# Messages of a graph layer sorted by one-hot products and split by edge direction

## The chip, the cores and the metric

The kernel runs on one core of one Trainium2 chip. The metric is the device time of one launch in microseconds; less is better. Before the change it is 2216.47 us, the median of three runs (2215.49 to 2220.41).

## The reference, cut to what matters

```python
def gnn(input, heads, tails, rel, W_self, b_self, W_rel, b_rel):      # N = 625, D = 512, R = 8, E = 10000
    h_self = input @ W_self.T + b_self
    H_all = jnp.einsum('rod,nd->rno', W_rel, input) + b_rel[:, None, :]   # 16 tables of 625 x 512
    msg_to_heads = H_all[rel, tails]
    msg_to_tails = H_all[rel + R, heads]
    agg = segment_sum(msg_to_heads, heads, N) + segment_sum(msg_to_tails, tails, N)
    return relu(h_self + agg)
x = x + gnn(layernorm(x), src, dst, edge_type_8, ...)
x = x + ffn(layernorm(x)[None], ...)[0]
```

Every edge sends a row of one of tables 0 to 7 to its head and a row of one of tables 8 to 15 to its tail: 20000 messages of 512 numbers, of which each of the 625 nodes sums its own. The second part, ffn, is an attention over 128 heads in 8 groups; it is left as it is by the change and takes most of the time.

## The kernel before

All of it is one program with an order written out by hand for each engine: SP issues the plain DMAs, POOL (GpSimd) the indirect ones, and semaphores tie the engines together. The 625 nodes are 5 row blocks of 125. Products are made to single precision out of a high and a low part of either factor, so `three` issues three matmuls for one; ACT makes the high part and DVE the low part by a subtraction (helpers `hi` and `lo`, lines 609 and 790; every such operation has that one line).

*Tables.* `table(r, i, k)` on TensorE makes table r, block by block, in PSUM banks 0 to 4, each block 4 x 3 matmuls of 512 columns (lines 1152 to 1154). Table 16 is the self product; it stays in the banks as the start of the sum. `drain_table` on DVE adds the bias (line 824), SP writes `hout` to `h_table` in DRAM and loads the weights of table r + 2 (`wr_raw`, 1 MB) as soon as those of table r are split. The tables run in a hardware loop over pairs.

*Order of the messages.* A message goes to tile (node block first, then place) so that each tile of 128 messages serves one block. POOL derives for each of the 125 x 160 messages the block it belongs to (`inb`); TensorE makes column sums (line 1174) and ranks (lines 1200 and 1201); DVE turns them into a slot number. Then POOL scatters the pair (table row, place in block) of each message to `slots` in DRAM, 160 indirect DMAs of 125 pairs (line 521), beside the tables. SP reads `slots` back to `srt` once all have landed.

*Messages.* When all tables are saved and `srt` is in, POOL gathers 161 tiles of 128 rows of 512 numbers (line 536, 256 KB each) into 8 buffers; ACT and DVE split each (`msg_h`, `msg_l`), DVE makes a one-hot of the places (`hot`, line 883), and TensorE adds `hot` times the rows to the block's bank, which `tile_block` names (lines 1223 and 1224; the bank number is loaded to a register for 8 tiles at once). Halfway `keys_weights` (line 1232) is put in. Then the bias of the self product, x1 (line 899), a layer norm, the small products of the ffn (to about 610 us), and 32 attention units.

## Time and profile before

| | us |
|---|---|
| median of three runs | 2216.47 |
| the profiled execution | 2214.34 |
| span of its profile | 2212.6 |
| TensorE busy | 2045.7 (92%) |
| POOL busy | 1100.3 (50%) |
| scatters, L521 x160, busy | 209.4 |
| gathers, L536 x161, busy | 158.5 |

The profile is of one execution, 1.7 us shorter in span than its device time. Times in the rows below are us from the start of the span. Matmuls are pipelined, so what one costs is read from the distance between starts, not from its length. A row of the timeline gives start, length, engine, line, operation and tiles, and in brackets how long the engine was idle before and what ended that.

### The profile page before, as it was taken

To read this page: it belongs to the slowest core of one execution; us is meant where nothing else is said; L and a number is where in the kernel's file an instruction comes from. 1 tells how busy PE (TensorE), PEld (TensorE's weight loads), DVE (VectorE), ACT (ScalarE), POOL (GpSimd) and SP (SyncE) were. 2 spreads that over 40 slices of the span, in tenths; PEclk is the share of its full clock that TensorE was granted. 3 is DMA by queue.
4 is the path that set the end of the run, shared out by engine and by line. 5 is a ranking of instruction groups with operands and counts; after the bars stand their busy time and mean duration, and the time that the engine had idled before them with its cause. 6 is when DMAs were issued, how large, how long until landed. Compare 5 with 4: busy or idle time off the path is not lost.

```text
span 2212.6 us, 35072 instructions
## 1 busy us (share of the span) xinstructions
PE 2045.7 (92%) x12346; PEld 1879.9 (85%) x12347; DVE 1231.6 (56%) x2301; ACT 704.5 (32%) x1006; POOL 1100.3 (50%) x1019
## 2 busy tenths in 40 slices
PE   6999917788779999999999999999999999999997
PEld 5777713343679999999999999999999999999995
DVE  5333306776455655566655556665556566555665
ACT  1111104453133333333333333333333333333343
POOL 3877777775054444444444445443444444444434
PEclk9999965675789999999999999999999999999999
DMA  6555527775012111112211211211111121121121
GB/s 207 181 175 162 159 44 245 206 205 163 21 65 99 65 61 74 66 60 75 84 64 60 79 60 60 98 64 60 67 73 60 68 91 64 60 79 61 43 82 46
DMA packets 57193, 208.07 MB, mean 94 GB/s; under 512 B 11360, under 2 KB 15744, under 8 KB 42050
## 3 DMA queue, kind: packets, MB, share of 16 engines
q1 hardware_dynamic: 39154, 165.00, 20.5%
q0 software_dynamic: 18000, 42.56, 7.5%
q8 instruction: 23, 0.38, 0.1%
q14 instruction: 16, 0.13, 0.0%
HBM read 183.94 MB, written 23.42 MB: 94 GB/s over the span
## 4 chain that ended last, share of the span: by engine, by line
PE 71%; POOL 11%; DMA 6%; issue 5%; DVE 5%; ACT 1%; SPq 0%; DVEq 0%; ACTq 0%; POOLq 0%
PE ps L1152 21%; PE ps L1154 20%; PE ps L1153 20%; POOL slots L521 9%; DMA msg<-h_table,srt 5%; PE ps L1326 5%; PE ps L1379 3%; POOL msg L536 1%; DVE msg_l L790 1%; ACT msg_h L609 1%; DMA wr_raw<-in_w_rel_t 1%; DVE ht_l L790 0%; DVE w_l L1098 0%; PE ps L1286 0%; PE ps L1299 0%
## 5 line engine op out<-in xcount | busy, mean ns | idle before, releaser
L1152 PE MATMUL ps<-z_h,w_h 128*128 128x314 f32 x2048 | 641.1, 313 | 3.8 <-DVE acc L1009 3.8
L1154 PE MATMUL ps<-z_h,w_l 128*128 128x314 f32 x2048 | 630.0, 308 | 0.0
L1153 PE MATMUL ps<-z_l,w_h 128*128 128x314 f32 x2048 | 627.6, 306 | 0.0
L544 POOL TENSOR_TENSOR w_l<-w_raw,w_h 128x512 fp32r<-128x512 f32 x256 | 334.9, 1335 | 224.2 <-ACT w_h L609 219.9
L1152 PEld LDWEIGHTS ps<-z_h,w_h 128*128 128x128 f32 x2048 | 386.4, 189 | 5.9 <-DVE acc L1009 4.0
L1153 PEld LDWEIGHTS ps<-z_l,w_h 128*128 128x128 f32 x2048 | 387.2, 189 | 0.2
L1154 PEld LDWEIGHTS ps<-z_h,w_l 128*128 128x128 f32 x2048 | 385.8, 188 | 0.0
L571 POOL TENSOR_TENSOR prob<-prob,srec 125x400 f32<-125x400 f32 x160 | 136.5, 853 | 486.9 <-DVE srec L1032 486.9
L1009 DVE TENSOR_TENSOR acc<-acc,ps 128x314 f32<-128x314 f32 x512 | 239.4, 478 | 124.5 <-PE ps L1154 124.4
L588 POOL TENSOR_TENSOR zacc<-zacc,zsq 128x628 f32<-128x628 f32 x128 | 197.2, 1541 | 134.8 <-ACT zsq L724 134.8
L699 ACT ACTIVATE prob<-prob 125x400 f32<-125x400 f32 x160 | 86.0, 537 | 528.4 <-DVE prob L1028 528.4
L521 POOL DMA_INDIRECT slots<-pk,slot x160 | 209.4, 1309 | 83.1 <-issue 83.1
L1152 PE MATMUL ps<-p_h,xn_h 128*125 128x400 f32 x640 | 229.5, 359 | 2.2 <-DVE p_l L790 2.2
L1043 DVE SCALAR_TENSOR_TENSOR z_l<-ps,g1u,z_h 128x628 fp32r<-128x628 f32 x128 | 111.6, 872 | 208.8 <-ACT zsq L724 208.8
L1154 PE MATMUL ps<-p_h,xn_l 128*125 128x400 f32 x640 | 222.2, 347 | 0.0
L1153 PE MATMUL ps<-p_l,xn_h 128*125 128x400 f32 x640 | 221.7, 346 | 0.0
L1223 PEld LDWEIGHTS ps<-msg_h,hot 128*125 128x125 f32 x161 | 41.4, 257 | 176.3 <-issue 175.5
L1223 PE MATMUL ps<-msg_h,hot 128*125 128x512 f32 x161 | 111.1, 690 | 85.9 <-DVE hot L883 80.1
L536 POOL DMA_INDIRECT msg<-h_table,srt x161 | 158.5, 985 | 53.4 <-issue 25.0
L720 ACT ACTIVATE z_h<-ps,g1u 128x628 fp32r<-128x628 f32 x128 | 100.5, 785 | 251.9 <-PE ps L1154 251.9
L1023 DVE TENSOR_TENSOR prob<-ps,brow 125x400 f32<-125x400 f32 x160 | 91.9, 574 | 117.3 <-PE ps L1154 112.1
L609 ACT ACTIVATE at_h<-ps 100x500 fp32r<-100x500 f32 x160 | 94.0, 587 | 191.7 <-PE ps L1379 191.7
(220 smaller groups left out, 3478.6 us busy)
## 6 DMA issues: line engine op xcount, KB each, us to landing
w_raw<-in_wz_w SPq DMA_DIRECT2D x64, 1024.0 KB, 4.8
wq_raw<-in_wq_t SPq DMA_DIRECT2D x32, 1024.0 KB, 6.7
h_table<-hout SPq DMA_DIRECT2D x80, 250.0 KB
wr_raw<-in_w_rel_t SPq DMA_DIRECT2D x17, 1024.0 KB, 13.0
brow<-bqk_rows SPq DMA_DIRECT2D x32, 195.3 KB
brel<-in_b_rel SPq DMA_DIRECT2D x17, 250.0 KB
wkv<-in_w_kv SPq DMA_DIRECT2D x4, 1024.0 KB
msg<-h_table,srt POOLq DMA_INDIRECT x161, 3.7
```

Of the source, the lines that this page charges most:

```text
L521: pool.indirect_dma_start(slots, bass.IndirectOffsetOnAxis(ap=slot[:, t:t + 1], axis=0), pk[:, t, :], None)\
L536: pool.indirect_dma_start(msg[:, k, :], None, h_table, bass.IndirectOffsetOnAxis(ap=srt[:, t, 0:1].bitcast(I32), axis=0))\
L544: pool.tensor_tensor(w1_l[f][:, h, :], w1_raw[:, h, :], w1_h[f][:, h, :].bitcast(F32), ALU.subtract).then_inc(S["w1_lo"], 1)
L571: pool.tensor_tensor(pj, pj, spread(srec[:, j % SR, :], [RB, HU, L]), ALU.mult)\
L588: pool.tensor_tensor(zacc[:, :], zacc[:, :], zsq[:, :], ALU.add).then_inc(S["z_acc"], 1)
L609: nc.scalar.activation(dst, source, ACT.Copy).then_inc(S[done], 1)
L1009: dve.tensor_tensor(a, a, ps[:, 2 + n % 2, 0:SC], ALU.add).then_inc(S["h_acc"], 1)
L1043: dve.scalar_tensor_tensor(out=z_l[k][:, h, :].rearrange("p (c n) -> p c n", c=2), in0=z_banks(h), scalar=g1u[:, h:h + 1], in1=z_h[k][:, h ...
L1152: pe.matmul(dst, lh, rh, start=start, stop=False)
L1153: pe.matmul(dst, lh, rl, start=False, stop=False)
L1154: return pe.matmul(dst, ll, rh, start=False, stop=stop)
L1223: pe.matmul(dst, hot[:, k, 0:RB], msg_h[:, k, :], start=False, stop=False)
```

## The change

The scatters, `slots` and `srt` are gone. The two directions of the edges are sorted separately, into 83 tiles each (`MD`; `MC` = 84 with padding), 166 in all. The sort is a product: for 5 columns of messages at a time (a group, `SB`; 32 groups, `SQ`) DVE writes two one-hots, of the tile number (`tile_hot`, 125 x 5 x 84) and of the lane in it (`lane_hot`, 125 x 5 x 128), POOL multiplies the first by the messages' two values (`tile_val`, 125 x 5 x 2 x 84), and TensorE adds `lane_hot` times `tile_val` into one PSUM bank a direction, 5 products of 168 columns a group. The groups stand behind table blocks 11 to 39 (`SORT_AT`), three buffers deep. `unpack` on DVE takes the sorted values apart into `row_i`, `place` and `tile_block`.

The tables are in the order 0 to 7, self, 8 to 15, no longer in a loop but written out, in three rotating banks 5 to 7, while banks 0 to 4 hold the sum from the self product on. `hout` has two buffers a block. The gathers of the first direction start when tables 0 to 7 are saved and both halves are unpacked; its tiles are summed behind table blocks 41 to 79, two a block and seven at the last (`TILES_AT`). The second direction follows when all is saved. The self bias is loaded by itself and split at the start; its high product is added right behind the self table. Loads are moved: `wq_raw0`, `w1_raw` and the small key weights to behind tables 3, 5 and 6, `wkt` to every 2 tiles of the second direction (every 4 tiles before), all four `wkv` parts (1 MB each) into it, `bvb` to after the sum. Much of SBUF is laid out anew; that and the steps of the ranks that only change shape are left out here. Bare lines are taken out too.

```diff
-MS = MT * EP // MP + NB
+MD = (E + NB * (MP - 1)) // MP
+MC = MD + MD % 2
 MR = 8
+SB = 5
+SN = ET // SB
+SQ = 2 * SN
+SK = 3
...
-    h_table = nc.dram_tensor("h_table", [R2 * N, D], F32, kind="Internal").ap()
+    h_table = [nc.dram_tensor(f"h_table{d}", [R * N, D], F32, kind="Internal").ap() for d in range(2)]
     x1_stash = nc.dram_tensor("x1_stash", [N, D], F32, kind="Internal").ap()
-    slots = nc.dram_tensor("slots", [MP * MS, 2], F32, kind="Internal").ap()
...
+    TABLES = tuple(range(R)) + (R2,) + tuple(range(R, R2))
+    SELF = R
+    def table_no(i):
+        return i if i < SELF else i - 1
+    SORT_AT = [2 * NB + 1 + q * (6 * NB - 1) // SQ for q in range(SQ)]
+    TILES_AT = [8 * NB + 1 + t // 2 if t < 2 * (8 * NB - 1) else 2 * R * NB - 1 for t in range(MD)]
+    KEYS_AT = MD + MD // 2
...
+        sp.dma_start(bself[:, :], b_rel[R2:R2 + 1, :]).then_inc(S["bself_in"], 16)
+        def next_wr(i):
+            if i + 2 <= R2:
+                sp.wait_ge(S["wr_hi"], i + 1)
+                sp.wait_ge(S["wr_lo"], i + 1)
+                load_wr(TABLES[i + 2], i % 2)
...
+        for i in range(R2 + 1):
+            if i == SELF:
+                next_wr(i + 1)
+                continue
+            j = table_no(i)
+            for b in range(NB):
+                if b == 3:
...
-        sp.wait_ge(S["srt_pad"], 2)
-        sp.dma_start(slots.rearrange("(p t) c -> p t c", t=MS), srt[:, :, :]).then_inc(S["slots_pad"], 16)
...
+        sp.wait_ge(S["table_mm"], NB * (R2 + 1))
+        for g in range(G):
+            sp.wait_ge(S["seg_mm"], MD + 2 * (g + 1))
+            sp.dma_start(wkt[:, g, :], wk_t[:, g, :]).then_inc(S["lm_in"], 16)
+        for kb in range(KB):
+            sp.wait_ge(S["seg_mm"], MD + 2 * G + 8 * (kb + 1))
+            sp.dma_start(wkv[:, kb, :], w_kv[:, kb, :]).then_inc(S["kv_in"], 16)
+        sp.wait_ge(S["agg_mm"], NB)
         sp.dma_start(bvb[:, :], b_v.to_broadcast([L, G * DK])).then_inc(S["kv_in"], 16)
...
-        for t in range(MT):
-            pool.indirect_dma_start(slots, bass.IndirectOffsetOnAxis(ap=slot[:, t:t + 1], axis=0), pk[:, t, :], None)\
-                .then_inc(S["scattered"], 16)
...
-        for b in range(NB):
-            pool.wait_ge(h_saved[b], 16 * R2)
-        pool.wait_ge(S["srt_in"], 16)
...
+        for q in range(SQ):
+            k = q % SK
+            pool.wait_ge(S["hots_ready"], 2 * (q + 1))
+            if q >= SK:
+                pool.wait_ge(S["sort_mm"], q + 1 - SK)
+            pool.tensor_tensor(tile_val[:, k, :, :, :],
+                               tile_hot[:, k, :, :].unsqueeze(2).to_broadcast([EP, SB, 2, MC]),
+                               vals[:, q * SB:(q + 1) * SB, :].unsqueeze(3).to_broadcast([EP, SB, 2, MC]),
+                               ALU.mult).then_inc(S["vals_hot"], 1)
...
+        pool.wait_ge(S["unpacked"], 2)
+        for d in range(2):
+            for k in range(2):
+                for b in range(NB):
+                    pool.wait_ge(h_saved[k][b], 16 * (R // 2) * (d + 1))
+            for n in range(MD):
+                t = d * MD + n
+                k = t % MR
+                if t >= MR:
+                    pool.wait_ge(S["msg_hi"], t + 1 - MR)
+                    pool.wait_ge(S["msg_lo"], t + 1 - MR)
+                pool.indirect_dma_start(msg[:, k, :], None, h_table[d],
+                                        bass.IndirectOffsetOnAxis(ap=row_i[:, d, n:n + 1], axis=0))\
+                    .then_inc(msg_in[k], 16)
...
+        act.wait_ge(S["bself_in"], 16)
+        hi(bself_h[:, :], bself[:, :], "bself_hi")
...
-        over_messages(act, split_msg, PAUSE + 3, hi_a1)
+        for i in range(1, R2 + 1):
+            split_wr(i + 1)
+            for t in range(MD):
+                if i > SELF and TILES_AT[t] // NB == table_no(i):
+                    split_msg(t)
+        for t in range(MD, 2 * MD):
+            split_msg(t)
+            if t == KEYS_AT + MR:
+                hi_a1()
...
+        def drain(n):
+            j, b = n // NB, n % NB
+            k = j % 2
+            if b == 0:
+                dve.wait_ge(brel_in[k], 16 * (j // 2 + 1))
+            dve.wait_ge(S["table_mm"], n + 1 if j < SELF else n + 1 + NB)
+            if j >= 2:
+                dve.wait_ge(h_saved[k][b], 16 * (j // 2))
+            dve.tensor_tensor(hout[:, k, b, :], ps[0:RB, 5 + n % 3, :], brel[:, k, :], ALU.add)\
+                .then_inc(S["hout_ready"], 1)
...
+        def hots(q):
+            k = q % SK
+            if q == 0:
+                dve.wait_ge(S["consts"], 9)
+            if q >= SK:
+                dve.wait_ge(S["sort_mm"], q + 1 - SK)
+            part = slice(q * SB, (q + 1) * SB)
+            dve.tensor_tensor(tile_hot[:, k, :, :], spread(tile_of[:, part], [EP, SB, MC]),
+                              tile_no[:, :].unsqueeze(1).to_broadcast([EP, SB, MC]), ALU.is_equal)\
+                .then_inc(S["hots_ready"], 1)
+            dve.tensor_tensor(lane_hot[:, k, :, :], spread(lane_of[:, part], [EP, SB, MP]),
+                              lane_no[:, :].unsqueeze(1).to_broadcast([EP, SB, MP]), ALU.is_equal)\
+                .then_inc(S["hots_ready"], 1)
...
+        def unpack(d):
+            dve.wait_ge(S["sort_mm"], SN * (d + 1))
+            link(dve.tensor_copy(sorted_i[:, :], ps[:, d, 0:MC]))
+            dve.tensor_scalar(place_i[:, :], sorted_i[:, :], MP - 1, None, ALU.bitwise_and)
+            link(dve.tensor_scalar(rel_i[:, :], sorted_i[:, :], MP.bit_length() - 1, None, ALU.arith_shift_right))
+            dve.tensor_copy(place[:, d, :], place_i[:, :])
+            link(dve.tensor_copy(rel_f[:, :], rel_i[:, :]))
+            link(dve.scalar_tensor_tensor(out=row_i[:, d, :], in0=rel_f[:, :], scalar=float(N), in1=ps[:, d, MC:2 * MC],
+                                          op0=ALU.mult, op1=ALU.add))
+            link(dve.tensor_scalar(tb[1][:, :], tile_no[0:1, :], base[0:1, d, 1:2], None, ALU.is_ge))
+            for b in range(2, NB):
+                to = tile_block[:, d, :] if b == NB - 1 else tb[b % 2][:, :]
+                link(dve.scalar_tensor_tensor(out=to, in0=tile_no[0:1, :], scalar=base[0:1, d, b:b + 1],
+                                              in1=tb[(b - 1) % 2][:, :], op0=ALU.is_ge, op1=ALU.add))
+            dve.nop().then_inc(S["unpacked"], 1)
...
+        split_wr(1)
+        dve.wait_ge(S["bself_hi"], 1)
+        lo(bself_l[:, :], bself[:, :], bself_h[:, :], "bself_lo")
+        for n in range(3):
+            drain(n)
...
+        drain(3)
...
+        drain(4)
...
+        drain(5)
...
+        split_wr(2)
+        for n in range(NB + 1, 2 * NB):
+            drain(n)
+        for i in range(2, R2 + 1):
+            split_wr(i + 1)
+            if i == SELF:
+                unpack(1)
+                continue
+            for n in range(NB * table_no(i), NB * (table_no(i) + 1)):
+                for q in range(SQ):
+                    if SORT_AT[q] == n + 1:
+                        hots(q)
+                for t in range(MD):
+                    if TILES_AT[t] == n:
+                        split_msg(t)
+                drain(n)
+                if n == SORT_AT[SN - 1] + 1:
+                    unpack(0)
...
+        for t in range(MD, 2 * MD):
+            split_msg(t)
+            if t == KEYS_AT + MR:
+                lo_a1()
...
+        def sort(q):
+            d, s, k = q // SN, q % SN, q % SK
+            pe.wait_ge(S["vals_hot"], q + 1)
+            for c in range(SB):
+                mm = pe.matmul(ps[:, d, 0:2 * MC], lane_hot[:, k, c, :],
+                               tile_val[:, k, c, :, :].rearrange("p a t -> p (a t)"),
+                               start=(s == 0 and c == 0), stop=(s == SN - 1 and c == SB - 1))
+            mm.then_inc(S["sort_mm"], 1)
...
+        def segments(ts):
+            if ts:
+                blocks = tile_blocks(ts[0] // MD, ts[0] % MD, len(ts))
+                for t, block_of in zip(ts, blocks):
+                    segment(t, block_of)
...
+        for i in range(R2 + 1):
+            pe.wait_ge(S["wr_hi"], i + 1)
+            pe.wait_ge(S["wr_lo"], i + 1)
+            if i == SELF:
+                pe.wait_ge(S["unpacked"], 2)
+                for b in range(NB):
+                    block_mm(i, b, ps[0:RB, b, :], False).then_inc(S["table_mm"], 1)
+                pe.wait_ge(S["bself_lo"], 1)
+                for b in range(NB):
+                    pe.matmul(ps[0:RB, b, :], ones_r[:, :], bself_h[:, :], start=False, stop=False)
+                continue
+            for b in range(NB):
+                n = NB * table_no(i) + b
+                if i == 0:
+                    pe.wait_ge(S["xn_lo"], b + 1)
+                if n >= 3:
+                    pe.wait_ge(S["hout_ready"], n - 2)
+                mm = block_mm(i, b, ps[0:RB, 5 + n % 3, :], True)
+                mm.then_inc(S["table_mm"], 1)
+                if n == 1:
+                    column_sums()
+                if n == 3:
+                    ranks()
+                for q in range(SQ):
+                    if SORT_AT[q] == n:
+                        sort(q)
+                ts = [t for t in range(MD) if TILES_AT[t] == n]
+                segments(ts)
+        for n in range(0, MD, MR):
+            segments([MD + m for m in range(n, min(n + MR, MD))])
+            if n <= KEYS_AT - MD < n + MR:
+                keys_weights()
+        for b in range(NB):
             pe.matmul(ps[0:RB, b, :], ones_r[:, :], bself_l[:, :], start=False, stop=True).then_inc(S["agg_mm"], 1)
```

## Rows read from the trace of the kernel before

**Rows 1.** The page: busy time, share of the span and instructions.

```profile
PE 2045.7 (92%) x12346; PEld 1879.9 (85%) x12347; DVE 1231.6 (56%) x2301; ACT 704.5 (32%) x1006; POOL 1100.3 (50%) x1019
```

**Rows 2.** Windows: stretch, length, busy of five engines, granted clock, DMA share, GB/s.

```profile
23.00:286.00 263.00, 247.29 (x1070) 195.10 (x1069) 98.81 (x123) 32.62 (x20) 189.01 (x149) 0.99 0.55 174
257.00:260.00 3.00, 3.00 (x8) 2.31 (x8) 0.92 (x2) 0.00 (x0) 1.09 (x1) 0.50 0.87 323
292.00:318.00 26.00, 0.00 (x0) 0.00 (x0) 0.00 (x0) 0.00 (x0) 20.82 (x18) 0.50 0.09 1
331.00:545.00 214.00, 172.79 (x403) 81.35 (x403) 144.29 (x323) 101.71 (x162) 158.51 (x161) 0.63 0.72 212
490.00:540.00 50.00, 44.55 (x78) 18.95 (x78) 34.82 (x79) 24.58 (x39) 36.84 (x39) 0.52 0.70 204
```

**Rows 3.** Timeline of POOL: the first and the last of 161 gathers.

```profile
331.17 1.00 POOL L536 DMA_INDIRECT msg<-h_table,srt  x1 [4.63 <-DMA srt<-slots]
...
537.48 0.94 POOL L536 DMA_INDIRECT msg<-h_table,srt  x1 [0.30 <-issue]
```

**Rows 4.** Timeline of three engines at a change of tables, and the tables' last matmul.

```profile
205.03 1.19 POOL L521 DMA_INDIRECT slots<-pk,slot  x1 [0.30 <-issue]
206.40 2.29 DVE L790 TENSOR_TENSOR wr_l<-wr_raw,wr_h 128x2048 fp32r<-128x2048 f32 x1 [6.26 <-ACT wr_h L609]
206.52 3.23 POOL L521 DMA_INDIRECT slots<-pk,slot  x1 [0.31 <-issue]
209.35 0.50 PE L1152 MATMUL ps<-wr_h,xn_h 128*125 128x512 f32 x1 [1.29 <-DVE hout L824]
...
285.94 0.39 PE L1154 MATMUL ps<-wr_h,xn_l 128*125 128x512 f32 x1
```

**Rows 5.** Groups of PE from 20 to 60 us: busy, mean ns of one.

```profile
L1200 PE MATMUL ps<-later_t,cs 80*125 80x161 f32 x20 | 3.6, 299 | 0.0
L1174 PE MATMUL ps<-ones,inb 125*80 125x125 f32 x20 | 2.3, 270 | 0.0
```

**Rows 6.** Timeline of POOL and DVE in the ranks.

```profile
26.23 1.92 POOL L502 TENSOR_TENSOR inb<-above 125x800 f32<-125x800 f32 x1
...
45.94 0.99 DVE L847 TENSOR_TENSOR rank<-rank,inb 125x800 f32<-125x800 f32 x1
...
49.87 0.79 DVE L860 SCALAR_TENSOR_TENSOR tb<-tile_no,base,tb 1x161 f32<-1x161 f32 x2
```

**Rows 7.** Timeline of POOL and DVE in the kernel's last stage.

```profile
2129.64 1.54 POOL L588 TENSOR_TENSOR zacc<-zacc,zsq 128x628 f32<-128x628 f32 x1 [1.13 <-ACT zsq L724]
2156.19 0.81 DVE L1112 SCALAR_TENSOR_TENSOR acc<-acc,znorm 128x628 f32<-128x628 f32 x1
2156.88 1.24 POOL L598 TENSOR_TENSOR zacc<-acc 128x628 f32<-128x628 f32 x1 [13.74 <-ACT acc L768]
2159.96 1.99 POOL L603 TENSOR_TENSOR zacc<-zacc,zsq 128x628 f32<-128x628 f32 x1
2160.47 2.15 DVE L790 TENSOR_TENSOR ht_l<-acc,ht_h 128x628 fp32r<-128x628 f32 x1
2163.79 2.00 POOL L603 TENSOR_TENSOR zacc<-zacc,zsq 128x628 f32<-128x628 f32 x1
```

**Rows 8.** Groups of DVE and ACT from 0 to 620 us.

```profile
L790 DVE TENSOR_TENSOR msg_l<-msg,msg_h 128x512 fp32r<-128x512 f32 x161 | 111.5, 693 | 68.0 <-ACT msg_h L609 67.5
L824 DVE TENSOR_TENSOR hout<-ps,brel 125x512 f32<-125x512 f32 x80 | 53.5, 687 | 62.5 <-DMA h_table<-hout 49.1 <-PE ps L1154 13.3
L883 DVE TENSOR_SCALAR hot<-node,srt 128x125 fp32r<-128x125 f32 x161 | 46.4, 288 | 49.9 <-DMA srt<-slots 49.2 <-PE ps L1224 0.7
L609 ACT ACTIVATE wr_h<-wr_raw 128x2048 fp32r<-128x2048 f32 x17 | 32.6, 1916 | 213.5 <-DMA wr_raw<-in_w_rel_t 213.5
```

**Rows 9.** Timeline of PE where messages waited in line; 21 matmuls, first and last.

```profile
449.44 0.39 PE L1224 MATMUL ps<-msg_l,hot 128*125 128x512 f32 x1
...
454.09 0.40 PE L1224 MATMUL ps<-msg_l,hot 128*125 128x512 f32 x1
```

More of the change, by code:

```diff
@@ L116, in build_layer @@
     vn = graph.put("vn", [RB, 2, NB])
-    wkv_at = graph.at
-    wkv = graph.put("wkv", [128, KB, 2 * G * DK])
-    bvb = graph.put("bvb", [L, G * DK])
-    table = Shelf(graph.at)
-    wr_raw = table.put("wr_raw", [128, 2, KB, D])
-    wr_h = table.put("wr_h", [128, 2, KB, D], F32R)
-    wr_l = table.put("wr_l", [128, 2, KB, D], F32R)
-    hout = table.put("hout", [RB, NB, D])
-    brel_at = table.at
-    brel = table.put("brel", [RB, 2, D])
-    side = Shelf(table.at)
-    srt = side.put("srt", [MP, MS, 2])
@@ L141, in build_layer @@
-    assert side.at <= nc.sbuf_usable_end
-    early = Shelf(early_at)
+    a1w = graph.put("a1w", [128, G, L])
+    a2w = graph.put("a2w", [L, L])
+    rowc = graph.put("rowc", [L, 2])
+    a1_h = graph.put("a1_h", [128, KB, L], F32R)
+    a1_l = graph.put("a1_l", [128, KB, L], F32R)
+    c1 = graph.put("c1", [L, 1])
+    bself_h = graph.put("bself_h", [1, D], F32R)
+    bself_l = graph.put("bself_l", [1, D], F32R)
+    node = graph.put("node", [MP, RB])
+    row_i = graph.put("row_i", [MP, 2, MC], I32)
@@ new lines, in build_layer @@
+    place = graph.put("place", [MP, 2, MC])
+    tile_block = graph.put("tile_block", [1, 2, MC], I32)
+    brel = graph.put("brel", [RB, 2, D])
+    hout_at = graph.at
+    hout = graph.put("hout", [RB, 2, NB, D])
+    x1 = Shelf(hout_at).put("x1", [RB, NB, D])
+    rows = Shelf(hout_at + 4 * NB * D).put("rows", [RB, NB, D])
+    wr_at = graph.at
+    wr_raw = graph.put("wr_raw", [128, 2, KB, D])
+    wr_h = graph.put("wr_h", [128, 2, KB, D], F32R)
+    wr_l = graph.put("wr_l", [128, 2, KB, D], F32R)
@@ L144, in build_layer @@
+    late = Shelf(wr_at)
+    wkv = late.put("wkv", [128, KB, 2 * G * DK])
+    wkt = late.put("wkt", [128, G, D])
+    assert late.at <= graph.at
+    msg_at = graph.at
+    msg = graph.put("msg", [MP, MR, D])
+    msg_h = graph.put("msg_h", [MP, MR, D], F32R)
+    msg_l = graph.put("msg_l", [MP, MR, D], F32R)
+    hot = graph.put("hot", [MP, MR, 128], F32R)
+    assert graph.at <= nc.sbuf_usable_end, (graph.at, nc.sbuf_usable_end)
+    early = Shelf(msg_at)
     above = early.put("above", [EP, NB + 1, MT])
@@ L195, in build_layer @@
     bq = lm.put("bq", [HG, G, L])
-    assert lm.at <= graph.at + LM_BYTES
+    bvb = lm.put("bvb", [L, G * DK])
+    assert lm.at <= graph.at
     att = Shelf(whole.at)
@@ L871, in _ @@
[L871 to L886 removed]
+        link(dve.tensor_copy(tile_of[:, :], pos_tile[:, :]))
@@ L1170, in column_sums @@
             pe.wait_ge(S["blocks_ready"], 1)
-            for b in range(NB):
-                for c in range(2):
-                    dst = ps[0:ET, 5 + c, b * EP:(b + 1) * EP] if b < 4 else ps[0:ET, 7, c * EP:(c + 1) * EP]
-                    mm = pe.matmul(dst, inb[:, b, c * ET:(c + 1) * ET], ones[0:EP, 0:EP], start=True, stop=True)
-            mm.then_inc(S["cs_mm"], 1)
-        def table(r, i, k):
-            pe.wait_ge(S["wr_hi"], r + 1)
-            pe.wait_ge(S["wr_lo"], r + 1)
-            for b in range(NB):
-                if first(r):
-                    pe.wait_ge(S["xn_lo"], b + 1)
-                else:
-                    pe.wait_ge(S["hout_ready"], NB * (r - 1) + b + 1)
-                cut = slice(b * RB, (b + 1) * RB)
-                for kb in range(KB):
-                    mm = three(ps[0:RB, b, :], xn_h[:, kb, cut], xn_l[:, kb, cut], wr_h[:, k, kb, :],
-                               wr_l[:, k, kb, :], kb == 0, kb == KB - 1 and not final(r, R2))
-                mm.then_inc(S["table_mm"], 1)
-                if first(r) and b == 1:
-                    column_sums()
@@ new lines, in sort, with block_mm @@
+        def sort(q):
[6 more added lines that the diff above has]
+            mm.then_inc(S["sort_mm"], 1)
+        def block_mm(i, b, dst, last):
+            cut = slice(b * RB, (b + 1) * RB)
+            for kb in range(KB):
+                mm = three(dst, xn_h[:, kb, cut], xn_l[:, kb, cut], wr_h[:, i % 2, kb, :], wr_l[:, i % 2, kb, :],
+                           kb == 0, kb == KB - 1 and last)
+            return mm
```

387 lines of the change are left out of this document (132 added, 255 removed).

## The prediction

> **What bounds the kernel now.** I read the page first. TensorE is busy 92% of the 2212.6 us span [rows 1], but that share belongs to the 32 attention units from 620 us on, which the change does not touch. So I read the time before them, by stage [rows 2]. From 23 to 286 us TensorE builds 17 tables of 5 blocks at full clock, busy 247 of 263 us. From 286 to 337 us it does nothing: the window 292 to 318 us has POOL alone, still scattering, with the DMA engines 9% busy. From 331 to 545 us messages are gathered and summed, and TensorE is busy only because its clock is at half and its rows overlap. Then the timeline of POOL: the first gather goes out at 331.17 and the last, the 161st, at 537.48 [rows 3], which is 206.3 us for 160 steps or 1.289 us each, paced by POOL issuing and the chain behind it. The end of the graph stage is thus: tables, rest of the scatters, 161 gathers, about 12 us of tail. What is late is POOL's two series, not TensorE.
>
> **What goes.** The 160 scatters and the read back of the slots: the 45 us from the last table matmul at 286.33 [rows 4] to the first gather at 331.17. And 83 of now 166 gathers (each direction is padded by itself, 5 tiles more in all) go beside tables 8 to 15, where only the other 83 follow the last table. If that were free, the gathers would end at about 286+8+82 x 1.289 = 400, a gain of 137 us. The rest of the working is what the hiding costs.
>
> **Step 1, up to block 10.** A block is 12 matmuls of 512 columns; such matmuls follow each other at 0.2325 us when nothing holds them (20 steps from 449.44 to 454.09, [rows 9]): 2.79 us. The first starts at 22.75. Two blocks (28.3), the column sums (20 instructions, 2.3 us, [rows 5]), block 2 (33.4), then a small new wait: DVE now splits bself, which waits for ACT behind the cs copies, ahead of the first drain, some 0.9 us. Block 3 ends at 37.1. The ranks are 40 instructions of 80 columns where 30 were; at the rate of [rows 5], 0.115 to 0.18 us each, 5 us: 42.1. Blocks 4 to 10: 61.6 us. DVE's rank chain is cut up with drains so that the three rotating banks come free in time; I cost that at nothing, since it has 14 us of table work over it.
>
> **Step 2, the sort, blocks 11 to 39.** 32 groups, each: DVE writes tile_hot (420 elements a partition) and lane_hot (640), POOL multiplies them into tile_val (840), TensorE runs 5 products of 168 columns. No row has a product like that; 0.115 us (a row of 125 columns) and 0.36 us (a two-instruction product of 161 columns) bound it [rows 5], so TensorE alone would need 29 x 2.79 + 160 x 0.115 to 0.36 = 99 to 139 us, and finish between 161 and 200. But look at DVE and POOL. DVE does 800 elements of two SBUF inputs in 0.99 us, so 1.31 us for both one-hots; POOL does 800 in 1.92, so 2.02 for tile_val [rows 6]. They do not run side by side: beside wr_l (2.29 us on DVE) a 1.19 us POOL instruction takes 3.23 [rows 4], and in the tail of the kernel POOL's sum goes from 1.54 to 1.99 and DVE's difference of the same length as a 0.81 us operation takes 2.15; there both engines repeat every 3.83 us (2163.79 after 2159.96) what takes 0.81+0.81+1.24+1.54 = 4.40 one after another [rows 7]. So a group costs between 0.87 x 3.33 = 2.90 and 3.33 us of the two together; I take 3.2, nearer the upper end since here POOL also waits for DVE's result. With six wr_l (13.7), the first unpack (1.5) and the last products (0.6), starting at 60.8 when wr_l of table 3 can begin: 60.8+13.7+102.4+1.5+0.6 = 179.0. That is over TensorE's cheap end and under its dear end; the range takes both. The drains (0.66 us, one input from PSUM) fit beside POOL's part.
>
> The Trainium skill, SBUF — State Buffer (on the engine side of SBUF), says the port pair that DVE and GpSimd share is an exclusive lock held for a whole instruction whenever a DVE operation has two SBUF inputs and a GpSimd one reads SBUF. It speaks against this change; taken to the letter a group would be 3.33 us and the sort would end at 183 instead of 179. The 3.83 against 4.40 us of [rows 7] is a little better than the letter of it.
>
> **Step 3, unpack.** TensorE may not start the self table before both unpacks, since it overwrites their banks. In front of the second one DVE has split_wr(9), which waits for ACT (1.92, [rows 8]) after block 39 (177) and takes 2.29: 181.2. Eight linked small operations at about 0.3 us (two of 161 elements took 0.79, [rows 6]) give 183.7. TensorE idles 4.8 us. After such a gap the clock drops (the window 257 to 260 us is at 0.50, right after a gap, [rows 2]) and comes back about 3.4 us later: 1.7 us.
>
> **Step 4, self table and bias.** 60 matmuls and 5 more: 15.2 us, to 200.7. POOL gathers its first eight tiles meanwhile.
>
> **Step 5, tables 8 to 15 with 83 tiles.** Block 40 alone 2.79. Blocks 41 to 78 carry two tiles, four more matmuls each, 3.72 us: 141.4. When messages wait in line these matmuls keep the same 0.2325 us, also over a load of tile_block to a register, which lies within those 20 steps [rows 9], so that load is costed at nothing; a cost of 0.5 us per load would be 20 us. New wait: at each table's start ACT splits weights (1.92) before the next messages, DVE splits them (2.29) before its messages (hot 0.29, msg_l 0.69, [rows 8]), so the two messages of the first block are ready 6.2 us after the table starts and wanted after 3.7: 2.2 us, six times, 13.2. Today's stall there is of that kind, 1.29 us [rows 4]. Elsewhere DVE has 2 x 0.98 + 0.69 + 0.46 = 3.1 us of work per 3.72. POOL needs 2.6. DMA: tables take (0.55 - 0.09) of 15.5 us per table, 1.43 us per block, and gathers 0.70 x 1.28 = 0.90 each [rows 2]: 3.2 us per 3.72. Tight, but I cost it at nothing. Block 79: 2.79. Its product ends at 200.7+2.8+141.4+13.2+2.8 = 360.9.
>
> **Step 6, hand-over.** Seven tiles are put before drain(79) on DVE: 7 x 0.98 from 357.9, so the last row block leaves DVE at 365.4 instead of 361.6. Landing and the first gather 3.5 us (gathers land in 3.7): 368.9.
>
> **Step 7, second direction.** 82 x 1.289 = 105.7, and 3 us for six MB of wkt and wkv now loaded beside it: 477.6, against 537.48. The tail loses five bias matmuls, 1.1 us. Gain 61.0 us. 2214.3 - 61.0 = 2153.3; the profiled execution lies 2.1 us under the median of the runs, so 2155.5.
>
> **Rivals.** (a) *TensorE is the bound of the sort* and messages are never late: sort ends at 161 (-18), no table-start waits (-13): 2125. For it: the schedule gives each group a whole block's lead. Against: [rows 7]. (b) *DMA is the bound*: no longer stretch shows more than 0.72 of DMA share. Held to that, 3.2 us of transfers per block need 4.4 instead of today's assumed 4.07 average (+13), and the first 48 tiles of the second direction, with 0.125 MB more per tile, 1.6 instead of 1.29 us (+12): 2180. Against: 0.87 was reached from 257 to 260 us. (c) *Messages late in every block*, by 1 us, because DVE has them and the drain in one order: 38 - 13: 2180. (d) *The clock falls to half in the sort and stays*, which ends slower: each block then costs up to 5.6+1.1 instead of 3.95 us, 29 x 2.7 = 79 us: 2235. It decides once about 23 of the 29 blocks run so. For it: from 490 to 540 TensorE is busy nine tenths and the clock stays at 0.52 [rows 2]. Against: it held 0.99 over the tables through a gap of over 1 us per table. (e) *It does not hide*: the first direction's gathers wait for something at the end of the tables, and gain and cost cancel: about 2216.
>
> **Chances.** Forecast 0.40, (a) 0.20, (b) 0.16, (c) 0.16, (d) 0.05, (e) 0.03. The range 2118 to 2198 reaches below (a) by a cheaper hand-over and over (b) and (c) by the dear end of the products, and leaves out (d) and (e). A measurement tells about 0.2%, 4.4 us. Faster 0.91, within 0.03, slower 0.06.
>
> **What would show it.** Last table matmul near 361 us and first gather of the second direction near 369; last gather near 478. Between 62 and 179 us TensorE waits for tile_val, POOL's tile_val or DVE's one-hots are longer than 2.0 and 0.8 us; if instead TensorE is back to back there, (a). A gap of 5 us at 179. Full clock over the tables; if not, (d). DMA share over 0.8 from 204 to 361 with rising landing times, and ACT waiting for messages: (b). A product of 168 columns over 0.36 us, or a wait for code in the now unrolled tables (660 to 780 us is unrolled too, without a gap), would break the sum.

## The result and the profile after

The median after is 2162.48 us (four runs, 2160.17 to 2165.67) against 2215.98 for the kernel before (four runs): 0.9757 of it, 95% interval 0.9738 to 0.9776. The forecast was 2156, range 2118 to 2198. The profiled execution took 2165.67 us, 3.2 over its median, so its stages are compared with the sum of the prediction in the profile's own terms (2153.3); against that it is 12.4 over, against the forecast of the median 6.5.

The page of after, TensorE to POOL, as [rows 1]:

```profile
PE 2032.2 (94%) x12526; PEld 1899.5 (88%) x12526; DVE 1293.5 (60%) x2391; ACT 701.2 (32%) x1011; POOL 954.1 (44%) x893
```

Windows of after, as [rows 2]: stretch, length, busy of PE, PEld, DVE, ACT, POOL, granted clock, DMA share, GB/s.

```profile
62.00:180.00 118.00, 102.24 (x502) 82.86 (x500) 102.24 (x120) 11.50 (x6) 51.78 (x32) 0.96 0.48 162
180.00:205.00 25.00, 24.92 (x98) 19.49 (x99) 6.29 (x11) 6.08 (x9) 9.67 (x10) 0.91 0.44 133
205.00:363.00 158.00, 147.42 (x615) 113.67 (x613) 103.02 (x205) 54.11 (x81) 69.84 (x74) 0.99 0.68 229
363.00:376.00 13.00, 3.06 (x6) 1.49 (x6) 2.90 (x7) 2.52 (x4) 6.62 (x7) 0.59 0.45 126
376.00:436.00 60.00, 43.48 (x87) 20.47 (x86) 37.06 (x86) 26.47 (x42) 46.59 (x45) 0.58 0.84 277
456.00:488.00 32.00, 24.32 (x48) 9.97 (x46) 19.72 (x47) 13.25 (x21) 25.79 (x21) 0.63 0.60 171
```

The 45 us in which TensorE stood are gone, and beside the tables (205 to 363) POOL now gathers while TensorE builds them at a granted clock of 0.99. The timeline of POOL, as [rows 3]: the first gather, the first and the last of the second direction, and behind 452 us the group of the last 25.

```profile
180.24 1.17 POOL L517 DMA_INDIRECT msg<-h_table,row_i  x1 [8.87 <-DVEq L848]
...
367.55 0.94 POOL L517 DMA_INDIRECT msg<-h_table,row_i  x1 [12.32 <-DMA h_table<-hout]
...
489.71 1.24 POOL L517 DMA_INDIRECT msg<-h_table,row_i  x1 [0.30 <-ACT msg_h L590]
```

```profile
L517 POOL DMA_INDIRECT msg<-h_table,row_i x25 | 30.7, 1227 | 14.0 <-ACT msg_h L590 11.5 <-issue 1.8 <-DVE msg_l L776 0.6
```

82 steps take 122.2 us, 1.490 each, where [rows 3] gave 1.289. POOL idles 0.30 between two gathers as before; what grew is the gather itself, from 0.95 to a mean of 1.23 us at the end. Three stretches make up the 16.5 us over 82 x 1.289: the first 57 steps at 1.365 (4.4), one pause of 7.6 at 445.4 us (6.3), and the 24 steps behind it at 1.53 (5.8).

The sort in after. Two waits of the stretch 62 to 175 us (us in total, times, longest), the 160 products (min/median/max ns), and a part of the timeline.

```profile
POOL tile_val L499 <- DVE lane_hot L829: 87.3, 32, 31.0
PE ps L1221 <- POOL tile_val L499: 9.4, 8, 2.1
```

```profile
L1221 PE MATMUL ps<-tile_val,lane_hot x160: 242/274/348, 65.2 to 173.4; 125*128 125x168 f32 x160
```

```profile
125.66 0.60 DVE L826 TENSOR_TENSOR tile_hot<-tile_of,tile_no 125x420 f32<-125x420 f32 x1
...
127.07 1.59 POOL L499 TENSOR_TENSOR tile_val<-tile_hot,vals 125x840 fp32r<-125x840 f32 x1 [3.63 <-DVE lane_hot L829]
127.51 1.60 DVE L826 TENSOR_TENSOR tile_hot<-tile_of,tile_no 125x420 f32<-125x420 f32 x1
...
128.72 0.79 PE L1221 MATMUL ps<-tile_val,lane_hot 125*128 125x168 f32 x5 [1.60 <-POOL tile_val L499]
```

tile_hot takes 0.60 us alone. Started beside tile_val it ends at 129.11, 0.45 after tile_val has: for nearly all of tile_val's time it stood.

The gap ahead of the self table, and the start of a table with messages:

```profile
173.23 1.91 ACT L590 ACTIVATE wr_h<-wr_raw 128x2048 fp32r<-128x2048 f32 x1 [15.68 <-PE ps L1181]
175.18 2.29 DVE L776 TENSOR_TENSOR wr_l<-wr_raw,wr_h 128x2048 fp32r<-128x2048 f32 x1 [1.31 <-ACT wr_h L590]
...
180.08 0.76 PE L1179 MATMUL ps<-wr_h,xn_h 128*125 128x512 f32 x1 [6.42 <-DVEq L848]
```

```profile
216.38 2.29 DVE L776 TENSOR_TENSOR wr_l<-wr_raw,wr_h 128x2048 fp32r<-128x2048 f32 x1 [1.32 <-ACT wr_h L590]
...
217.65 0.40 PE L1181 MATMUL ps<-wr_h,xn_l 128*125 128x512 f32 x1
...
219.71 0.49 PE L1244 MATMUL ps<-msg_h,hot 128*125 128x512 f32 x1 [1.66 <-DVE hot L855]
```

The distance from 217.65 to 219.71, 2.06 us, occurs six times to a hundredth.

### The profile page after: what moved, and what is told of

Its sections match the earlier page's. It is cut to its first block, busy times and chain, and to the rows that moved or that the text cites. A ratio compares the mean times of both kernels' runs of the same rounds, so it can differ in the third digit from the quotient of the medians.

```text
span 2163.9 us, 34254 instructions
## 1 busy us (share of the span) xinstructions
PE 2032.2 (94%) x12526; PEld 1899.5 (88%) x12526; DVE 1293.5 (60%) x2391; ACT 701.2 (32%) x1011; POOL 954.1 (44%) x893
## 4 chain that ended last, share of the span: by engine, by line
PE 81%; DVE 6%; DMA 4%; issue 4%; POOL 3%; ACT 2%; SPq 0%; DVEq 0%; POOLq 0%; ACTq 0%
PE ps L1179 23%; PE ps L1181 23%; PE ps L1180 23%; PE ps L1374 5%; DMA msg<-h_table,row_i 3%; PE ps L1427 3%; POOL tile_val L499 2%; PE ps L1244 1%; ACT wr_h L590 1%; DVE msg_l L776 1%; PE ps L1245 1%; DVE wr_l L776 1%; DMA wr_raw<-in_w_rel_t 1%; ACT msg_h L590 0%; DVE ht_l L776 0%
## 5 line engine op out<-in xcount | busy, mean ns | idle before, releaser
L517 POOL DMA_INDIRECT msg<-h_table,row_i x166 | 171.6, 1034 | 148.0 <-ACT msg_h L590 60.8
L1057 DVE TENSOR_REDUCE ssum<-prob 125x4 f32<-125x400 f32 x160 | 91.2, 570 | 96.6 <-ACT prob L685 96.6
L776 DVE TENSOR_TENSOR at_l<-ps,at_h 100x500 fp32r<-100x500 f32 x160 | 108.4, 678 | 63.5 <-ACT at_h L590 63.5
L1179 PE MATMUL ps<-wr_h,xn_h 128*125 128x512 f32 x340 | 138.1, 406 | 8.3 <-DVEq L848 6.4
```

Source lines behind the costliest of these rows:

```text
L517: pool.indirect_dma_start(msg[:, k, :], None, h_table[d], bass.IndirectOffsetOnAxis(ap=row_i[:, d, n:n + 1], axis=0))\
L776: dve.tensor_tensor(dst, source, part.bitcast(F32), ALU.subtract).then_inc(S[done], 1)
L1179: pe.matmul(dst, lh, rh, start=start, stop=False)
```

## What is to be told apart

Theory L: the loads of `wkt` and `wkv` slow the second direction, and the 3 us that I gave them were too few. Theory P: a gather is held while DVE's `msg_l` runs, and the loop repeats at a pace at which that happens every time. This is the row of after on which P rests, from the locked stretch:

```profile
455.54 0.68 DVE L776 TENSOR_TENSOR msg_l<-msg,msg_h 128x512 fp32r<-128x512 f32 x1
...
457.13 0.68 DVE L776 TENSOR_TENSOR msg_l<-msg,msg_h 128x512 fp32r<-128x512 f32 x1
```

```profile
455.75 1.29 POOL L517 DMA_INDIRECT msg<-h_table,row_i  x1 [0.30 <-DVE msg_l L776]
457.34 1.29 POOL L517 DMA_INDIRECT msg<-h_table,row_i  x1 [0.30 <-DVE msg_l L776]
```

The msg_l of 455.54 ends at 456.22, and the gather that started at 455.75 ends 0.82 later. Of the 83 gathers of this direction 51 start within a msg_l. The 45 that start 0.09 to 0.52 us into it are lengthened, and each ends 0.81 to 0.82 us after msg_l does; the six that start later within it last 0.94 to 0.97, and the 32 that start outside last 0.94 to 1.01 (the longest of these start within a `hot`).

## Experiments on the second direction

A ratio is taken against the kernel before, run again beside the variant. The intervals of e1 to e7 and e10 overlap that of after (0.9738 to 0.9776), so what these edits do is read from their traces, one execution each; only those of e8, e11 and e12 lie clear of it.

**e1, values last.**

```diff
-            sp.wait_ge(S["seg_mm"], MD + 2 * G + 8 * (kb + 1))
+            sp.wait_ge(S["seg_mm"], 2 * MD - 3)
             sp.dma_start(wkv[:, kb, :], w_kv[:, kb, :]).then_inc(S["kv_in"], 16)
```

> The four 1 MB loads of wkv wait for the last messages instead of going out beside them; wkt and the keys stay. The second direction took 122.2 us for 82 gathers (1.490 each) where 108.7 were forecast. Theory L (loads): the 6 MB beside the gathers are what was priced too low; then gathers 103 to 141 go at 1.28 instead of 1.38 us and those after the keys at 1.3 instead of 1.53, last gather near 480, 2153 us. Theory P (phase): a gather that starts while DVE's msg_l runs lasts until that has ended, and after the pause for the keys the loop repeats every 1.53 us with each gather in that place, loads or not; then only 103 to 141 gain (4 us), those after the keys stay at 1.5 to 1.6, 2158 us.

2164.3 us, 0.9759 (0.9727 to 0.9791) of before. The 82 steps take 122.4 us, as in after, and the end is as slow:

```profile
L517 POOL DMA_INDIRECT msg<-h_table,row_i x25 | 31.4, 1256 | 13.5 <-ACT msg_h L590 12.3 <-DVE msg_l L776 0.6 <-issue 0.6
```

L falls for the 4 MB of `wkv`. P had the end right; the 4 us that it granted to the steps before did not come either (1.362 us a step, where after has 1.365).

**e2, keys in the tail.** `keys_weights()` stands behind the last bias product, `hi_a1()` and `lo_a1()` beside the layer norm.

> The keys' matmuls (64 of 100 columns, 9.05 us) are moved from the middle of the second direction to the gap after the last message, with their two evictions. Theory P: the pause of 6.3 us in the gathers is gone and the 24 gathers behind it go at 1.27 to 1.35 instead of 1.53, 5 us more; the keys fill 7.3 us in which TensorE stands and cost 2 us there: 2153. Theory L: the loads are spread over the same tiles, so the pace stays 1.4 and only the pause is gained: 2158.

2158.76 us, 0.9737 (0.9708 to 0.9767). 110.9 us for the 82 steps, 11.3 fewer: no pause, and the gathers behind 452 us last 0.99 us at a mean:

```profile
L517 POOL DMA_INDIRECT msg<-h_table,row_i x23 | 22.8, 992 | 7.0 <-issue 4.3 <-DVE msg_l L775 2.4 <-ACT msg_h L590 0.3
```

The last gather is 10.1 us earlier, the span only 5.5: the keys cost 4 to 5 us in the tail, not 2. They take 10.6 us there and the transposes behind them wait.

**e3, low part by one input.**

```diff
+            if t < MD:
                 lo(msg_l[:, k, :], msg[:, k, :], msg_h[:, k, :], "msg_lo")
+            else:
+                dve.tensor_scalar(msg_l[:, k, :], msg[:, k, :], 0.0, None, ALU.mult).then_inc(S["msg_lo"], 1)
```

> In the second direction msg_l is written as the message times zero, an operation with one SBUF input in the place of the difference of two; the low part of those messages is thereby left out of the sum. Theory P: no gather of that direction is longer than 0.96 us, the pace after the keys is 1.25 to 1.3 instead of 1.53 (6 us), and the tiles before them gain 2 to 4 us: 2153. Theory L, or a phase that has to do with DVE's time alone: gathers after the keys still last 1.1 to 1.4 us, at most 2 us gained: 2161.

2154.23 us, 0.9724 (0.9693 to 0.9754). Both loads and the pause (9.75 us here) are there, yet every stretch outside the pause goes at 1.25 to 1.29 us (means of ten steps). Groups of POOL behind 452 us and of DVE over the direction:

```profile
L517 POOL DMA_INDIRECT msg<-h_table,row_i x25 | 24.1, 963 | 16.1 <-DVE msg_l L861 14.0 <-issue 2.1
```

```profile
L861 DVE TENSOR_SCALAR msg_l<-msg 128x512 fp32r<-128x512 f32 x83 | 40.5, 488 | 55.1 <-ACT msg_h L590 54.8
```

So msg_l is what lengthened the gathers, and the loads, all of them, are not. One thing it does not show: that two inputs matter. Seven gathers of this direction started within a msg_l with one input and were held too (1.02 to 1.16 us, again the rest of msg_l plus 0.82), against the 0.96 at most that P had expected. What helps here is mostly that msg_l is short (0.49 for 0.69 us), so that a gather seldom meets it.

**e10, low part in halves.**

```diff
+                cut = slice(0, D // 2)
+                dve.tensor_tensor(msg_l[:, k, cut], msg[:, k, cut], msg_h[:, k, cut].bitcast(F32), ALU.subtract)
+                cut = slice(D // 2, D)
+                lo(msg_l[:, k, cut], msg[:, k, cut], msg_h[:, k, cut], "msg_lo")
```

> In the second direction each msg_l is written by two operations of 256 columns instead of one of 512, with the same result. If a gather waits for the end of one operation and not for DVE as such, it can start between the halves: by the law read from after and its variants (a gather that starts within msg_l ends 0.82 us after msg_l does, all others last 0.95) the longest gather falls from 1.43 to about 1.15 us, the pace behind the keys from 1.54 to at most 1.42, 3 to 6 us gained in all: 2157. Rival: POOL gets no turn between two operations that stand back to back, gathers still last up to 1.4 us: 2162 or slower by DVE's added time.

2160.3 us, 0.9751 (0.9722 to 0.978). 115.6 us for the 82 steps, 6.5 fewer, with two inputs as before. From the ninth gather behind the pause on the pace is 1.285, where after has 1.54. But the longest gather is still 1.43, not 1.15. Ten gathers that started in a first half ended 0.82 us after that half; ten others were held until the second half was done too, the first ones behind the pause among them:

```profile
459.42 0.43 DVE L862 TENSOR_TENSOR msg_l<-msg,msg_h 128x256 fp32r<-128x256 f32 x1
459.75 0.43 DVE L776 TENSOR_TENSOR msg_l<-msg,msg_h 128x256 fp32r<-128x256 f32 x1
```

```profile
459.57 1.43 POOL L517 DMA_INDIRECT msg<-h_table,row_i  x1 [0.30 <-DVE msg_l L776]
```

A gather can thus go between two operations that follow each other, but does not always; what decides it is not shown.

**e4, evictions of the keys later.**

```diff
-            if t == KEYS_AT + MR:
+            if t == KEYS_AT + 3 * MR:
```

(on ACT and on DVE)

> The keys' matmuls stay where they are; only their evictions on ACT and DVE are put 16 tiles later in those engines' order (behind tile 148 instead of 132; before the change they stood two rounds of the ring later than the keys, the change put them right behind). ACT then has no need to stand for the keys (10.5 us in the trace of after) and the ring of eight buffers covers most of their 10.4 us, as in the kernel before. Theory P: the largest distance of two gathers falls from 7.6 to under 3 us (5 us gained); what follows is either the loop at 1.27 (6 us more) or that at 1.54, since the phase it falls into is not fixed by the order: 2151 or 2157. Rival: the pause comes from TensorE itself and stays at 7 us: 2162.

2154.17 us, 0.9716 (0.9683 to 0.9748). The pause is gone (largest distance 1.79 us), 114.1 us for the 82 steps. It was made by the place of the keys' eviction: in after ACT stands from 439.8 to 450.3 with messages landed behind it.

```profile
439.15 0.63 ACT L590 ACTIVATE msg_h<-msg 128x512 fp32r<-128x512 f32 x1 [0.43 <-DMA msg<-h_table,row_i]
450.26 0.50 ACT L590 ACTIVATE a_h<-ps 128x400 fp32r<-128x400 f32 x1 [10.47 <-PE ps L1263]
450.66 4.27 ACT L590 ACTIVATE msg_h<-msg 128x512 fp32r<-128x512 f32 x8
```

The other traces agree: a pause of 6.9 to 10.3 us stands at this step in all nine that have the keys' matmuls and evictions where after has them, and in none of e2, e4, e11 and e12. (The kernel before had these evictions 24 tiles, three rounds of the ring, behind the keys; the expectation says two.)

But the slow pace is there all the same, here from e4 behind 452 us, so the pause is not its cause:

```profile
L517 POOL DMA_INDIRECT msg<-h_table,row_i x21 | 26.2, 1247 | 6.4 <-ACT msg_h L590 4.9 <-issue 1.2 <-DVE msg_l L776 0.3
```

This trace is of an execution of 2157.39 us. The four executions of e4 lie in two pairs, 2157.39 and 2157.11, and 2150.37 and 2151.23, and these are the two times, 2157 and 2151, that P gave for the slow and the quick pace. The same program may thus take either pace; no quick execution was traced, so that is not shown.

## Experiments on the sort, the tables and the parts of the gain

**e8, all gathers last.** `TILES_AT = [2 * R * NB - 1] * MD`, in chunks of eight; the last block's drain ahead of its messages.

> The sort stays; the first direction's tiles are no longer summed beside tables 8 to 15 but all 83 behind the last block, before the second direction. By the steps of the prediction: the tables then end at 197.5 + 40 x 2.79 = 309, 75 gathers are left of the first direction, 75 x 1.29 = 97, and the second direction takes its 122 us: last gather near 528 instead of 490, 2201 us; of the 53 us gained, about 38 are then the hiding and 15 the sort. Rival: the hidden gathers cost nearly what they save (the table blocks took 3.72 instead of 2.79 us and waited six times), then 2175.

2209.65 us, 0.9979 (0.9962 to 0.9997). Windows of e8: tables without messages, first direction, second direction.

```profile
180.00:312.00 132.00, 129.94 (x549) 102.72 (x549) 45.74 (x56) 17.59 (x15) 8.74 (x9) 0.98 0.43 152
312.00:409.00 97.00, 81.88 (x154) 34.59 (x154) 67.13 (x153) 45.04 (x72) 74.53 (x74) 0.60 0.69 199
409.00:535.00 126.00, 92.74 (x251) 48.37 (x249) 74.32 (x172) 52.87 (x86) 93.61 (x84) 0.65 0.72 226
```

The stages came near what was worked out (tables end at 308.7 for 309, last gather 532.7 for 528), the time 9 us over the 2201 expected. The change without the hiding is worth 0.2%: the tables end 22 us later than before (308.7 for 286.3), which eats half of the 45 us of the scatters. This is not the price of the sort alone, since the second direction of e8 has the pause and the slow pace too: 123.2 us for 82 steps, 17.5 more than at 1.289. Of the 53 us, 47 come from hiding half the gathers; with the scatters of before nothing could be hidden, since the last of them went out at 325 us, behind the tables.

**e9, one product of five.** `for c in (range(SB) if s in (0, SN - 1) else range(1))` in `sort`.

> Of the five products of a sort group four are left out in all groups but the first and last of each direction (112 of 160 products), so most edges are left out of the sums; DVE and POOL do all their work. If TensorE bounds the sort, the last product comes 112 x 0.112 = 12.5 us earlier, at 161. If the one-hots and products of DVE and POOL do, TensorE's time turns into waits for tile_val and the last product comes at 169 or later.

Four of the five products are left out in 28 of the 32 groups, and with them most edges. One execution, 2172.57 us, 10 over the median of after; its second direction, with other rows to gather, takes 127.9 us, so only its sort is read. The last product is at 169.9, 3.5 us earlier for 12.5 us of TensorE work less. The rest turned into waits:

```profile
PE ps L1221 <- POOL tile_val L499: 16.1, 10, 2.1
```

**e5, one-hots two blocks ahead.** `if SORT_AT[q] == n + 2` for `n + 1`.

> DVE writes the one-hots of a group two blocks ahead of its products instead of one. In after the sort ended at 173.5 and TensorE waited for tile_val eight times, 9.4 us. If TensorE is otherwise the bound (blocks of 2.79 and products at 0.112: 98.8 + 3.4 of half clock), seven of these waits go and the last product is at 166: 2154. Rival: DVE and POOL, whose SBUF work excludes each other (0.58 + 0.81 + 1.59 a group, 95 us, and 13.7 of weights), are within 3 us of bounding it themselves: sort ends at 171 or later, 2160.

2160.54 us, 0.9746 (0.9712 to 0.9779): not told apart from after by its time. In its trace the last product is at 168.8, 4.6 earlier, between the two theories.

```profile
PE ps L1221 <- POOL tile_val L499: 6.6, 5, 2.1
```

With e9: DVE and POOL, taking turns, need nearly the time that TensorE needs. From the first to the last tile_val after takes 106.4 us for 31 groups, less 13.2 of weights 3.0 a group; e5, with lead, 102.1 less 15.5, 2.79.

**e6, weights in quarters.** ACT and DVE split `wr_raw[:, k, kb, :]` behind the messages of block kb instead of all four parts at the table's start.

> In tables 9 to 14 of the messages' stage the next table's weights are split in four parts, one behind the messages of each of the first four blocks, on ACT (4 x 0.6) and on DVE (4 x 0.6), instead of all at the table's start. The six waits of 2.06 us for messages go, and nothing takes their place, since DVE has 3.1 us of work per block of 3.72 and a part adds 0.6: last table matmul at 347 instead of 359, 2150 us. Rival: DVE becomes the bound at 3.7 us per block with its queue (two messages, a drain, a part), and each block waits some 0.2 us: half of the gain, 2156.

2158.35 us, 0.9737 (0.9707 to 0.9766). First and last drain of tables 8 to 15 in e6 and in after:

```profile
202.06 0.69 DVE L831 TENSOR_TENSOR hout<-ps,brel 125x512 f32<-125x512 f32 x1
...
355.31 0.68 DVE L831 TENSOR_TENSOR hout<-ps,brel 125x512 f32<-125x512 f32 x1
```

```profile
200.58 0.69 DVE L815 TENSOR_TENSOR hout<-ps,brel 125x512 f32<-125x512 f32 x1
...
361.95 0.69 DVE L815 TENSOR_TENSOR hout<-ps,brel 125x512 f32<-125x512 f32 x1
```

153.3 for 161.4 us: all six waits are gone (12.4), two new ones of 2.96 and 2.13 have come, and the last store lands 1.7 us later behind the last drain. So 8 us of 12 are gained in the tables, and 6.4 when the last store has landed.

**e7, unpack and drain first.**

> Two orders on DVE alone: the second unpack stands ahead of the split of table 9's weights (it was behind a wait for ACT of 1.92 and the split of 2.29), and in the last block the drain stands behind the third message instead of the seventh. My steps: the gap ahead of the self table falls from 6.7 to 2.6 us, and the last row block leaves DVE about 3 us earlier relative to the last table matmul, so the gap behind it falls from 9.9 to 7: last table matmul 4 us and first gather of the second direction 7 us earlier, 2155. Rival: the split of table 9 is then late for nothing, but the landing of the last store (4 us) grows, since it meets the gathers: 2158.

2158.57 us, 0.9737 (0.9706 to 0.9767). The gap ahead of the self table is 3.08 for 6.69 us; the drain of the last row block starts 0.4 us behind the start of the last table matmul (355.57 after 355.15) where it was 2.9, and its store lands 6.0 us behind the drain instead of 4.9. First gather of the second direction at 362.27, 5.3 earlier: between the two theories. That the store takes longer because it meets more gathers is argued, not shown.

**e11, all of it together** (e5, e6, e7, e4 and e10).

> The orders that gained are put together: one-hots two blocks ahead (4.6 us by its trace), weights in quarters (8.1 over the tables, 1.7 given back behind them), unpack and drain first (4 and 3, if they add), the keys' evictions later and msg_l of the second direction in halves (7 and 4, and 6 behind the keys). If they add: last gather near 489.7 - 36 = 454, 2128 us. Rival: DVE, which carries all of them, becomes late in the tables and the quarters' gain falls to half, and the phase goes back to its slow loop before the keys: 2138. Over 2145 would mean that the steps overlap more than the traces show.

2137.46 us, 0.9638 (0.9613 to 0.9663), with e12 the fastest kernel, 25 us under after. The steps do not add fully: the last gather is at 461.6 for 454. The rival's time came, but not for its reason: the tables keep their gain (147.9 us from the first to the last drain, 153.3 in e6). The row blocks' stores queue up: the last row block leaves DVE at 340.5 and POOL waits until 352.0, 11.5 us where after has 4.9.

```profile
352.02 0.94 POOL L517 DMA_INDIRECT msg<-h_table,row_i  x1 [16.43 <-DMA h_table<-hout]
```

**e12, weight loads on a queue of their own** (issued by ACT).

> The version with all orders together, and the six weight loads of 1 MB of tables 11 to 16 are issued by ACT on a queue of its own instead of by SP, where they stood in one line with the stores of the row blocks. In the version before it, the last five stores left one after another at 2 us each up to 351 us, 10.5 us behind the last row block, where in after it is 4.9: the one queue, 2.5 MB a table at about 130 GB/s, is the bound of a table of 18.6 us. Theory Q: with the loads gone from it, the store queue is never behind, the first gather of the second direction comes 5 to 6 us behind the last row block instead of 11.7, 2131 us. Rival: the DMA engines themselves are the bound (share 0.73 over the tables); then the last stores land as late as before and messages become late, 2137.

2137.29 us, 0.9655 (0.9632 to 0.9679): no difference. The last store lands 8.4 us behind the last row block, earlier than 11.5, but in the tables a bias, queued on SP behind stores that now move beside the loads of ACT, comes late, and TensorE stands 6.0 us at 287.8. DVE and the window around it in e12:

```profile
291.52 0.69 DVE L836 TENSOR_TENSOR hout<-ps,brel 125x512 f32<-125x512 f32 x1 [8.43 <-DMA brel<-in_b_rel]
```

```profile
283.00:291.00 8.00, 5.20 (x23) 3.84 (x21) 0.08 (x1) 3.62 (x7) 1.89 (x2) 0.95 0.73 247
```

The wait moved from the end into the tables, so the rival's 2137 came without its reason, stores that land as late as before. By these two runs the transfers are close to the bound at 18.6 us a table in either order. Whether DMA engines or the queue hold them stays open; while the last stores of e11 leave alone (341 to 350 us) the DMA share is only 0.3, so there it is not that all 16 engines are busy.

## Why the prediction was right, and which term was off

| step | predicted, us | after |
|---|---|---|
| 1, block 10 ends | 61.6 | 60.4 |
| 2, sort ends | 179.0 | 173.5 |
| 3, gap ahead of the self table | 4.8 | 6.7 |
| 4, self table and bias end | 200.7 | 197.5 |
| 5, from there to the last table matmul | 160.2 | 161.9 |
| 6, from there to the second direction's first gather | 8.0 | 8.1 |
| 7, its 82 steps | 108.7 | 122.2 |
| last gather | 477.6 | 489.7 |

**Steps 1, 3 to 6** held within 2 us each. Step 5 was right in its parts: the waits at the tables' starts, priced at 2.2 us (its own 6.2 less 3.7 is 2.5), are 2.06 six times, and e6 shows that they are the split of the weights. The register loads and the DMA share (0.68, full clock) cost nothing, as said, so rivals (b), (c), (d) and (e) did not come; e11 and e12 show how near (b) was: two microseconds less a table, and the stores fall behind. In step 3 the chain of ACT, the split and the small operations is 6.9 us long where 6.7 were worked out; the gap is longer because the last products came 0.3 us behind the block that starts the chain, and not 2.

**Step 2** was mis-sized by 4.3 us (113.1 behind block 10 for 117.4), and ended 5.5 early with step 1. "A group costs between 2.90 and 3.33" took POOL's tile_val at 2.02 us; it lasts 1.59, and a group costs 3.0. That the two engines take turns was right, and e9 bears it out, so rival (a) in its pure form is refuted: without most of TensorE's products the sort is only 3.5 us shorter. The products' 0.112 us lie just under the cheap end of 0.115 to 0.36. The Trainium skill (SBUF — State Buffer, Who interferes with whom) states the exclusive port pair that the prediction weighed; the trace agrees with it to 0.15 us: tile_hot at 1.60 for 0.60 us, where a full wait for tile_val would give 1.75.

**Step 7 failed**, and it is the term of the sum that was mis-sized, by 13.5 us. "82 x 1.289, and 3 us for six MB" took a pace for a constant. The runs show three things in its place. First, the price of the loads is not there (e1, e3). Rival (b) had 12 us here for transfers, but its reason did not hold either: from 376 to 436 us the DMA share is 0.84 in after and 0.86 in e3, which goes at 1.26. Secondly, the pace is 0.30 plus the length of a gather, and that length depends on where DVE's msg_l lies: 0.95 outside, up to 1.43 inside (e10, which only splits the operation, takes 6.5 us out of the stage; e3, which shortens it, 9.7). The 1.289 taken for a constant was itself such a mean: 47 of the 161 gathers of before last over 0.97 us, in after behind 454 us all do. Thirdly, the pause: the change puts the keys' evictions right behind the keys on ACT and DVE, where they had stood three rounds of the ring behind the keys; I read the diff for the keys' place and not for theirs (e4, 8 us).

Part of the nearness is luck. The 5.5 us by which the sort ended early outweigh the 4.1 that steps 3 to 6 cost more, and so pay for 1.4 of the 13.5. And the forecast of the median took the profiled execution to lie 2.1 us under it, as before, where it lay 3.2 over: so the median is only 6.5 off where the traced execution is 12.4 off.

Why 1.54 and not another pace can be worked out as an estimate, though no run varies it by itself. In the slow stretch a message's msg_l runs, by the median, from 4.37 to 5.06 us after the start of its gather. At a pace of 1.54 the third gather behind starts at 4.62, within it, lasts until 5.06 + 0.82, and with 0.30 the next comes 1.56 later: it keeps itself going. At 1.27 the third behind starts at 3.81, ahead of it, and the fourth at 5.08, at its end, where gathers are not lengthened, and that keeps itself going too. The kernel before ran at or near the second pace all the time (1.26 to 1.36 over tens), after at the first behind the keys, as did e1 and e4, with every gather held. What sends the loop into one or the other stays open: it is in the slow one in e4, without a pause, and not in e2, without the keys. The Trainium skill (SBUF — State Buffer, SBUF: two separate sides) warns of something close to it: the descriptors of a DMA issued by GpSimd are made on GpSimd, and a DVE operation in a two-port mode locks it out. I applied the port rule to the sort and not to the gathers. The Trainium skill (SBUF — State Buffer, Who interferes with whom) names one-input operations that can enter such a mode, which fits the seven gathers held in e3; of a tensor_tensor, such as msg_l in after, it says that it has no such mode and was not seen to stall a DMA. Here 45 gathers are held by one, and the measurement decides.

## What to carry to other kernels

The pace of a loop over several engines, read as a mean in a trace, is a property of its phases, not of its parts: when work is moved into such a loop, look for the instruction that lengthens with its neighbour, list its lengths by what runs at its start, and ask for which paces the overlap repeats. When a block of work is moved in a hand-written order, look where each engine's share of it now stands; an eviction put right behind its matmuls stops the whole queue behind it. And undo the parts one by one: here the rewritten sort, with the slower second direction that came with it, brought 0.2% and the overlap that it allowed 2.1%.

## What the runs showed of the hardware

- A gather on POOL that starts 0.09 to 0.52 us into a DVE msg_l of 0.69 us ends 0.82 us after it (after, 45 gathers, 0.99 to 1.43 us long); outside a DVE operation it lasts 0.95. Starts of 0.05 to 0.08 us were held too (before, e1), of 0.00 to 0.04 not (before, e4, e10). With msg_l in two halves of 0.42 us ten gathers went between the halves and ten waited for both (e10).
- Products of 168 columns in the reduced fp32 format follow each other at 0.112 us (after, median of the starts within a group, 65 to 173 us).
- A DVE operation of 0.60 us started beside a POOL operation of 1.59 lasts 1.60: it ends 0.45 us after the other (after, 127.07 and 127.51 us).
- Stores of 250 KB to DRAM on one queue left at 2 us each, 123 to 139 GB/s at a DMA share of 0.3, with nothing else running (e11, 341 to 350 us).
